# Four-layer graph network: stores from SyncE, the maximum spread by a transpose, merged small VectorE steps, new instruction orders

**Profiler page.** One profiled execution on the slowest core, in us unless ns is written; L12 is line 12 of the kernel. 1 busy time (PEld: TensorE's weight loads), 2 busy tenths in 40 slices (PEclk: granted clock), 3 DMA queues, 4 the chain that ended last, 5 costly groups with the idle time before them and its releaser, 6 DMA issues.

```text
span 516.5 us, 14629 instructions; the slowest of 8 cores (510.5 to 516.5 us)
## 1 busy us (share of the span) xinstructions
PE 488.1 (94%) x6156; PEld 387.0 (75%) x6156; DVE 399.3 (77%) x795; ACT 366.5 (71%) x711; POOL 29.4 (6%) x40
## 2 busy tenths in 40 slices
PE   5999999999999999999999999999999999997890
PEld 2676668645898896686799868756998897997780
DVE  0847826768564888966857685898999999999996
ACT  0543535578948855899833759988897998797774
POOL 1010000000001100010001200011001000000003
PEclk9999999999999999999999999999999999999996
DMA  8952000014002204312000133202203120200003
GB/s 227 279 107 84 1 1 1 0 29 134 5 1 86 80 4 104 42 43 63 1 3 2 41 63 105 84 4 79 84 3 114 56 84 1 86 4 3 3 4 122
DMA packets 18821, 28.91 MB, mean 56 GB/s; under 512 B 5770, under 2 KB 7947, under 8 KB 18756
## 3 DMA queue, kind: packets, MB, share of 16 engines
q1 hardware_dynamic: 16880, 21.68, 15.7%
q0 software_dynamic: 1440, 5.24, 3.0%
q10 hardware_dynamic: 436, 1.05, 0.8%
HBM read 25.76 MB, written 2.21 MB: 54 GB/s over the span
## 4 chain that ended last, share of the span: by engine, by line
PE 62%; DVE 16%; ACT 10%; DMA 5%; issue 4%; POOL 1%; SPq 0%; POOLq 0%; DVEq 0%; ACTq 0%
PE banks L1565 34%; PE banks L1751 14%; ACT tm L1472 6%; PE banks L1600 5%; DMA f_rows<-f_dram 3%; PE banks L1556 3%; PE banks L1786 2%; DVE tm L1194 2%; PE banks L1805 1%; DVE nm L1212 1%; DMA f_dram<-rows 1%; DMA w<-in_L_gnn_mlp_w_dram 1%; DVE moments L1122 1%; DVE regionA L1157 1%; POOL moments L882 1%
## 5 line engine op out<-in xcount | busy, mean ns | idle before, releaser
L1472 ACT ACTIVATE tm<-f_rows,steep 128x512 bf16<-128x512 f32 (+1 forms) x224 | 140.9, 716 | 8.6 <-DMA f_rows<-f_dram 8.0
L1751 PEld LDWEIGHTS banks<-regionB,tm 128*128 128x128 bf16 (+1 forms) x1536 | 51.5, 97 | 6.6 <-issue 3.2
L1751 PE MATMUL banks<-regionB,tm 128*128 128x66 bf16 (+1 forms) x1536 | 53.5, 193 | 2.3 <-DVE tm L1201 1.6
L1201 DVE TENSOR_TENSOR tm<-tm,priorT 128x2048 bf16<-128x2048 bf16 x32 | 39.0, 1223 | 19.5 <-ACT tm L1472 19.5
L1565 PE MATMUL banks<-wx,regionA 128*128 128x256 f32 (+2 forms) x224 | 51.2, 380 | 0.0
L1565 PEld LDWEIGHTS banks<-wx,regionA 128*128 128x128 f32 x224 | 41.7, 189 | 6.8 <-issue 1.0
L882 POOL TENSOR_TENSOR moments<-moments,minus_half 128x4 f32<-128x4 f32 (+1 forms) x17 | 20.7, 1217 | 397.9 <-DVE moments L1128 396.3
L1565 PE MATMUL banks<-regionA 128*128 128x512 f32 x96 | 42.9, 596 | 0.0
L1565 PEld LDWEIGHTS banks<-regionA 128*128 128x128 f32 x96 | 17.8, 190 | 19.3 <-issue 19.1
L1751 PE MATMUL banks<-regionA,tm 128*128 128x66 bf16 (+1 forms) x768 | 26.6, 193 | 2.0 <-DVE tm L1194 1.6
L1751 PEld LDWEIGHTS banks<-regionA,tm 128*128 128x128 bf16 (+1 forms) x768 | 25.2, 97 | 2.6 <-DVE tm L1194 1.8
(11 more groups left out here) (270 smaller groups left out, 1012.0 us busy)
## 6 DMA issues: line engine op xcount, KB each, us to landing
f_rows<-f_dram SPq DMA_DIRECT2D x56, 256.0 KB, 4.0
xTA<-in_xT_dram POOLq DMA_DIRECT2D x3, 512.0 KB, 6.1
xB<-in_x_dram POOLq DMA_DIRECT2D x3, 512.0 KB, 6.2
wx<-in_L_gnn_W_fc_dram SPq DMA_DIRECT2D x2, 512.0 KB, 10.1
tm<-in_adj_dram SPq DMA_DIRECT2D x1, 1024.0 KB, 6.7
out_dram<-tC POOLq DMA_DIRECT2D x2, 512.0 KB, 4.2
w<-in_L_gnn_mlp_w_dram ACTq DMA_DIRECT2D x2, 256.0 KB, 6.1
xTC<-in_xT_dram SPq DMA_DIRECT2D x2, 256.0 KB, 5.8
```

What stands on the lines that cost most here:

```text
L1201: dve.tensor_tensor(x, x, mask, ALU.min).then_inc(L[l].T_ready.sem, 1)
L1472: act.activation(out, f1[:, :], ACT.Relu, scale=STEEP, bias=at(l, r).steep[:, t, h:h + 1]).then_inc(L[l].step_ready.sem, 1)
L1751: last = pe.matmul(out[:, at_t * n:(at_t + 1) * n], w[:, j, t * P:(t + 1) * P], x, start=(at_t == 0 and j == 0 and part == 0), stop=(t == ...
```

**Starting point.**

| measure | value |
| --- | --- |
| median of 3 runs | 518.72 us |
| time of the profiled execution | 518.78 us |
| its span, first to last instruction of the slowest core (core 7) | 516.5 us |
| spans of the eight cores | 510.5 to 516.5 us |
| PE (TensorE matmul) busy | 488.1 us, 94% of the span |
| DVE (VectorE) busy | 399.3 us, 77%, 795 instructions |
| ACT (ScalarE) busy | 366.5 us, 71%, 711 instructions |
| POOL (GpSimd) busy | 29.4 us, 6%, 40 instructions |
| granted TensorE clock, mean of core 7 | 0.992 |

**Reference program.**

```python
def _gat(inp, adj_mask, W, a):              # twice in the first layer, 512 and 256 wide
    h = inp @ W
    f1, f2 = h @ a[:F_, 0], h @ a[F_:, 0]
    e = leaky_relu(f1[:, :, None] + f2[:, None, :], 0.2)
    if adj_mask is not None:
        e = where(adj_mask[None] > 0, e, -9e15)
    return elu(einsum('bij,bjf->bif', softmax(e, axis=2), h))

def _L1_gnn_ref(x, adj, prior, W, a_src, a_dst, beta_tilde, W_out):      # 8 heads of 32
    x_proj = einsum('bnd,hdf->bhnf', x, W)
    e = leaky_relu(e_src[..., :, None] + e_dst[..., None, :], 0.2)
    e = e + softplus(beta_tilde) * log(prior + 1e-6)
    attn = softmax(where(adj > 0, e, neg_inf))
    h = einsum('bhij,bhjf->bhif', attn, x_proj)
    return h.transpose(0, 2, 1, 3).reshape(B, N, D) @ W_out.T

# _L2_gnn_ref, _L3_gnn_ref: 4 heads of 64, leaky_relu, mask, softmax, product with the heads' values, elu

x = _layernorm(x + _L0_gnn_ref(x, adj, ...))
x = _layernorm(x + _L1_gnn_ref(x, adj, adj[None], ...))
x = _layernorm(x + _L2_gnn_ref(x, adj, ...))
x = _layernorm(x + _L3_gnn_ref(x, adj, ...))
```

**Modification.** The diff does the following:

- The stores of graphs 0 to 2 are issued by SyncE instead of GpSimd.
- The first half of the score weights of layers 2 to 4 is written with its sign turned, so that f1's column holds -f1. One subtraction of the maximum over both columns replaces a subtraction and an addition; clipping and scales change sign with it. In layer 4 each product of the set-up is two instructions.
- The maximum is spread by a transpose of a broadcast column instead of a diagonal and a matmul; the step `rows` 2 is gone.
- One reciprocal serves all four tiles of a graph, except for graph 3 in layer 4, which works in halves.
- For graphs 0 to 2 in layer 4 the ELU and residual steps take all four tiles in one instruction.
- The orders of all engines are new, TensorE's banks among them.

The lists of orders are cut to parts of SyncE's and VectorE's and the whole of GpSimd's; ScalarE's and TensorE's are re-ordered in the same manner. The rest of the diff is whole.

```diff
@@ -52,187 +52,183 @@
 SCHEDULE = {
     "sync": """
...
-        3:f1.2.3 3:f1.2.5 3:f1.2.6 3:f1.2.7 1:fw.4 1:f1.4.1 1:f1.4.0 1:f1.4.2 1:f1.4.3 2:fw.4 2:f1.4.0 2:f1.4.3 2:f1.4.2
-        2:f1.4.1 3:store_y.0 3:store_y.1""",
...
+        1:f1.3.0 1:f1.3.1 1:f1.3.3 2:fw.3 2:f1.3.0 2:f1.3.1 2:f1.3.2 0:store_y 2:f1.3.3 3:fw.2 3:f1.2.0 3:f1.2.3
+        3:f1.2.1 3:f1.2.4 3:f1.2.2 3:f1.2.5 3:f1.2.7 3:f1.2.6 1:fw.4 1:f1.4.0 1:f1.4.1 1:f1.4.3 1:f1.4.2 2:fw.4 2:f1.4.3
+        2:f1.4.1 2:f1.4.0 2:f1.4.2 1:store_y 2:store_y 3:store_y.0 3:store_y.1""",
...
     "vector": """
-        0:score_weights.0.0 0:score_weights.0.1 0:adjacency 0:prior_max 0:score_weights.1 0:top.0 0:score.0.0
-        0:score.0.1 0:masks.0 0:masks.1 0:wide_weights.0.0 0:wide_weights.0.1 0:wide_weights.0.2 0:wide_weights.0.3
-        0:pT_sum.0 0:pT_sum.1 0:pT_sum.2 0:den 0:score_weights.2 0:score_weights.3 0:score_weights.4 0:divide.0
...
+        0:adjacency 0:score_weights.0.0 0:score_weights.0.1 0:score_weights.1 0:score_weights.2 0:masks.0 0:top.0
+        0:masks.1 0:score.0.0 0:score.0.1 0:wide_weights.0.0 0:wide_weights.0.1 0:wide_weights.0.2 0:wide_weights.0.3
+        0:pT_sum.0 0:score_weights.3 0:score_weights.4 0:pT_sum.1 0:pT_sum.2 0:prior_max 0:den 0:divide.0 0:fold.0.0
+        0:divide.1 0:centre.2 0:fold.0.1 0:divide.2 0:fold.1.0 0:divide.3 0:fold.1.1 0:fold.2.0 0:fold.3.0 0:fold.2.1
...
-        2:quotient.4.0 3:N.4.3 2:quotient.4.1 3:combine.4.0.0.0 1:stats.4.2 3:combine.4.0.1.0 2:residual3.4.0.0
-        2:residual3.4.1.0 3:combine.4.1.0.0 1:shift.4 2:residual3.4.0.1 3:combine.4.1.1.0 2:residual3.4.1.1 2:stats.4.0
-        2:stats.4.1 3:quotient.4.0 3:combine.4.0.0.1 2:stats.4.2 3:combine.4.0.1.1 3:residual3.4.0.0 3:combine.4.1.0.1
-        2:shift.4 3:combine.4.1.1.1 3:residual3.4.0.1 3:quotient.4.1 3:stats.4.0 3:residual3.4.1.0 3:residual3.4.1.1
...
+        2:quotient.4.0 3:N.4.2 2:quotient.4.1 3:combine.4.0.0.0 3:N.4.3 3:combine.4.0.1.0 1:stats.4.0 2:residual3.4.0.0
+        3:combine.4.1.0.0 1:stats.4.1 3:combine.4.1.1.0 2:residual3.4.0.1 3:quotient.4.0 3:combine.4.0.0.1 1:stats.4.2
+        2:stats.4.0 3:combine.4.0.1.1 2:stats.4.1 3:combine.4.1.0.1 2:stats.4.2 1:shift.4 3:combine.4.1.1.1
+        3:residual3.4.0.0 3:quotient.4.1 3:residual3.4.0.1 2:shift.4 3:residual3.4.1.0 3:stats.4.0 3:residual3.4.1.1
         3:stats.4.1 3:shift.4 3:norm.4""",
...
     "gpsimd": """
-        1:load_x 2:load_x 0:load_res 0:rstd.1 0:rstd.2 3:load_x 1:load_res 1:rstd.1 0:rstd.3 1:rstd.2 0:rstd.4
-        2:load_res 2:rstd.1 3:load_res 3:ones 0:store_y 2:rstd.2 3:rstd.1 1:rstd.3 2:rstd.3 3:rstd.2 3:rstd.3 1:rstd.4
-        2:rstd.4 1:store_y 2:store_y 3:rstd.4.0 3:rstd.4.1""",
+        1:load_x 2:load_x 0:load_res 0:rstd.1 0:rstd.2 3:load_x 1:load_res 1:rstd.1 0:rstd.3 1:rstd.2 2:load_res
+        2:rstd.1 3:ones 3:load_res 0:rstd.4 2:rstd.2 3:rstd.1 1:rstd.3 2:rstd.3 3:rstd.2 3:rstd.3 1:rstd.4 2:rstd.4
+        3:rstd.4.0 3:rstd.4.1""",
 }
 
 
@@ -261,6 +257,11 @@
 def in_halves(l, g):
 
     return l == 4 and g == len(PLACE[0]) - 1
+
+
+def in_one(l, g):
+
+    return l == 4 and g < len(PLACE[0]) - 1
 
 
 def jobs_of(g, step, *at):
@@ -495,7 +496,6 @@
             ly.fr = rows_sb[place % 2][row:row + H, :]
             ly.f1_dram = f1_dram.get((l, place))
             ly.mx = sb(f"mx{name}", [16, 1])
-            ly.dg = sb(f"dg{name}", [16, 8])
             if l in WIDE:
                 ly.M, ly.top = sb(f"M{name}", [P, 1]), sb(f"top{name}", [P, 1])
                 ly.u, ly.v = sb(f"u{name}", [P, NT, 1]), sb(f"v{name}", [P, NT, 1])
@@ -510,8 +510,11 @@
                 ly.parts = [view(st.region[:, 0:n]), view(st.region[:, n:2 * n]),
                             view(st.region[:, 2 * n:2 * n + n // 2].bitcast(BF16))]
                 ly.steep, ly.top = sb(f"steep{name}", [P, NT, H]), sb(f"top{name}", [P, H])
-                ly.z = ly.r = sb(f"z{name}", [P, NT, H])
-            ly.rec = ly.u2 = sb(f"rec{name}", [P, NT, H])
+                ly.zu = sb(f"zu{name}", [P, NT, 2, H])
+                ly.z = ly.r = ly.zu[:, :, 0, :]
+                ly.rec = ly.u2 = ly.zu[:, :, 1, :]
+            if l in WIDE:
+                ly.rec = ly.u2 = sb(f"rec{name}", [P, NT, H])
             if l:
                 moments = sb(f"moments{name}", [P, 11 * NT])
                 ly.bn = tiles(moments[:, 0:6 * NT], NT)
@@ -539,14 +542,14 @@
         f1_slot_loaded = [ctx.enter_context(nc.semaphore(f"f1_slot{k}_loaded")) for k in range(F1_RING)]
         for l, ly in L.items():
             H = HEADS[l]
-            ly.col_steps = signal(f"col_steps{l}_", 4)
+            ly.col_steps = signal(f"col_steps{l}_", 4 if l in WIDE else 3)
             ly.exp_ready = signal(f"exp_ready{l}_", 4 if l == 1 else 3)
             ly.h_ready = signal(f"h_ready{l}_", 8 if l == 0 else 4)
             if l in MULTI:
                 ly.xT_ready = signal(f"xT_ready{l}_", 2)
                 ly.f1_written = Transfers(ctx, nc, f"f1_written{l}", STAGE[l])
                 ly.rows_out = signal(f"rows_out{l}_", 1)
-                ly.row_steps = signal(f"row_steps{l}_", 3)
+                ly.row_steps = signal(f"row_steps{l}_", 2)
             if l != 2:
                 n = KH if l == 0 else 2
                 ly.elu_steps = signal(f"elu_steps{l}_", (3 if l in WIDE else 2) * n)
@@ -558,7 +561,7 @@
             else:
                 ly.step_ready = signal(f"step_ready{l}_", NT * H)
                 ly.T_ready = signal(f"T_ready{l}_", H)
-                ly.head_steps = signal(f"head_steps{l}_", (3 if l == 2 else 2) * H // 2 + 4)
+                ly.head_steps = signal(f"head_steps{l}_", (3 if l == 2 else 2) * H // 2 + 3)
                 ly.product_ready = signal(f"product_ready{l}_", 4 if l == 2 else 2)
                 ly.rest1_ready = signal(f"rest1_ready{l}_", 2)
                 ly.rest2_ready = signal(f"rest2_ready{l}_", 2)
@@ -601,7 +604,7 @@
 
         def quotient_step(l, r, q):
 
-            return head_step(l, HEADS[l] // 2, 2, q) if in_halves(l, r) else head_step(l, HEADS[l] // 2, 2 * q + 2)
+            return head_step(l, HEADS[l] // 2, 2, q) if in_halves(l, r) else head_step(l, HEADS[l] // 2, q + 2)
 
         def heads_done(l, r, h):
 
@@ -641,7 +644,7 @@
             if name == "h":
                 return [(ly.h_ready, at[2] * NT + at[1] + 1)]
             if name == "M":
-                return [(ly.col_steps, 3)]
+                return [(ly.col_steps, 2)]
             if name == "priorT":
                 return [(priorT_made, at[0] + 1)]
             if name == "den":
@@ -694,6 +697,10 @@
         def half(x, q):
 
             return x[:, 2 * q:2 * q + 2, :].rearrange("p t d -> p (t d)")
+
+        def span(x, l, r, q):
+
+            return flat_of(x) if in_one(l, r) else half(x, q)
 
         def flat(x, t):
 
@@ -801,8 +808,16 @@
                     sp.dma_start(f1_rows[f1_slot[r, job]][:, :], at(l, r).f1_dram[h].partition_broadcast(P)).then_inc(
                         f1_slot_loaded[f1_slot[r, job]], 16)
 
-                def store_y(r, half):
-
+                def store_y(r, half=None):
+
+                    if half is None:
+                        if y_stored.last(r):
+                            sp.wait_ge(*y_stored.last(r))
+                        sp.nop(nofuse=True)
+                        sp.wait_ge(L[4].normed.sem, L[4].normed.upto(r, NT))
+                        sp.dma_start(y_out[r].rearrange("(t p) d -> p t d", p=P), C_of(r).t[:, :, :]).then_inc(
+                            y_stored.sem(r), 16)
+                        return
                     sp.nop(nofuse=True)
                     if half == 0:
                         sp.wait_ge(L[4].normed.sem, L[4].normed.upto(r, 2))
@@ -862,15 +877,6 @@
                     gp.wait_ge(*product_done["h", 0].through(r))
                     gp.memset(B_of(r).h_any[:, :, D + 16:D + 17], 1.0).then_inc(const_made, 1)
 
-                def store_y(r):
-
-                    if y_stored.last(r):
-                        gp.wait_ge(*y_stored.last(r))
-                    gp.wait_ge(L[4].normed.sem, L[4].normed.upto(r, NT))
-                    gp.nop(nofuse=True)
-                    gp.dma_start(y_out[r].rearrange("(t p) d -> p t d", p=P), C_of(r).t[:, :, :]).then_inc(
-                        y_stored.sem(r), 16)
-
                 def rstd(r, l, half=None):
 
                     ly, mem = L[l], at(l, r)
@@ -882,7 +888,7 @@
                     gp.tensor_tensor(mem.rstd[:, ts], mem.ve[:, ts], minus_half[:, ts], ALU.pow).then_inc(
                         ly.rstd_ready.sem, 1)
 
-                return {"rstd": rstd, "ones": ones_column, "load_x": load_x, "load_res": load_res, "store_y": store_y}
+                return {"rstd": rstd, "ones": ones_column, "load_x": load_x, "load_res": load_res}
 
             whole_program("gpsimd", steps_of())
 
@@ -906,14 +912,19 @@
                     if first + part:
                         dve.wait_ge(scored.sem, first + 2 * part)
```

(78 more changed lines are left out.)

**Predicted.** TensorE was taken to set the pace from 20 to 380 us, VectorE to be nearly full up to 500 us. VectorE savings of 3.3 us behind 380 us, with orders and stores at 0, took 518.7 to 515.4 us, range 509.5 to 520.5.

**Outcome.** Run time went up by 1.1%.

The changed kernel takes 524.63 us, median of 5 runs (523.36 to 525.03), against 518.99 us before in the same comparison. The ratio is 1.0113, 95% interval 1.0097 to 1.0129: about 5.9 us slower. (Some executions showed a lower granted clock on one die and took longer; all ratios, and the times given as a range, leave them out, while the medians count them.)

The account below looks back on a forecast made before the run.

Parts of the forecast that it names:

- new orders counted as 0: Both stretches: new orders win at most TensorE's idle 2.8 and 7.4 us, can also lose; counted 0, some us each way.
- The other side: Behind 380 us: a step placed too early stops its engine, then TensorE; idle time triples, 530.2 us; slower by over 2%: 0.03.
- The saving on VectorE: Behind 380 us, where VectorE is busy 118.2 of 120 us: less VectorE work counts nearly its full length, 3.3 us.
- The single terms: VectorE behind 380 us: diagonal 1.1 us, subtractions 0.8, reciprocals 1.3 less 0.3 given back, merged residual halves 0.4.
- The stores: At the end, graph 2's store, 0.75 us on GpSimd, lies beside the path, since ScalarE's last normalisation awaits VectorE's shift; 0.

**Why the prediction was wrong.**

Forecast were 515.4 us and a small gain; measured were 524.63 us, 1.13% slower (1.0097 to 1.0129), with the saving by the code as forecast in sign and the cost of the new orders left out.

**The main cause is the new order of the first steps.** Three moved steps, put alone into the kernel before, make it 1.0113 times as long (1.0059 to 1.0167), the same ratio as the whole change, with a wide interval. They are: both halves of the first block's projection together in TensorE's list, the adjacency step first in VectorE's list, and the score weights of the third attention ahead of the first maximum. Taking the first two back in the changed kernel leaves 1.0035 (1.0012 to 1.0057), that is 4.0 us less.

**How it costs.** With the new order TensorE gets two matmuls instead of four before it must wait for the second half of the weights. On four of eight cores it then ran at half pace, at 1.2 GHz instead of 2.4, up to 18 to 21 us: sixteen matmuls and twelve small ones took 15.1 to 16.8 us, against 10.6 on the slowest core before. On the other four it was fast early and waited 3.1 to 4.0 us for score weights. VectorE could begin these only at 21.4 us (core 0), since the adjacency step ahead of them waited for transfers until 19.8; before, they began at 12.5 us (core 7). The two hide each other: with only TensorE's part put back all eight cores wait 3.2 to 4.9 us and the kernel takes 526.2 us. The third move showed when the adjacency step alone was put back (524.0 us, one execution): the slowest core then waits 3.8 us ahead of the first maximum, since VectorE stands 7.8 us before the score weights of the third attention, whose transfer has not landed.

**The step that failed: new orders counted as 0, because TensorE is busy almost everywhere.** The same code in the old orders takes 517.59 us, so the new orders cost 7.0 us where the sum has 0. I read TensorE's 357 busy us of 360 as a limit for what orders can win, gave what they can lose no term, and left the first 20 us out of the sum altogether. But there TensorE had no wait over 0.3 us on any core from its first matmul to 60 us, so a new wait replaces no old one; it is made up only in part much later (TensorE of the slowest core is 7.5 us further behind at 60 us and 4.7 at 500 us). Part of it could have been priced from the kernel before. There the adjacency step needs two transfers, of which the second is issued at 11.39 us and lands 7.7 us later, at 19.1:

```profile
11.39 0.50 SPq L762 DMA_DIRECT2D beta<-in_L_gnn_beta_tilde_dram  x1
...
28.55 3.64 PE L1565 MATMUL banks<-wx,regionC 128*128 128x258 f32 x16
```

The step itself (1.6 us) and the 10.1 us of score weights behind it then end at about 30.8 us, where they had ended at 22.6 us, and TensorE begins the product that needs them at 28.55 us. The slack of 5.9 us was gone in one moved word, and 2.3 us of waiting could be foreseen; the half-paced start could not be read from these rows. The range, 509.5 to 520.5 us, left 5.1 us above the forecast for all this, from no row.

**The other side was named in kind, but in the wrong place.** The prediction's way to a slower kernel was a step placed too early that stops its engine and then TensorE. That is what happened; but I looked for it behind 380 us, where it would have tripled TensorE's idle time. TensorE's idle time there fell: 120 us hold 115.5 busy us, against 112.6 (on the slowest cores, and not quite the same work, since the delay shifts it).

**The saving on VectorE was right in sign and too large.** Forecast were 3.3 us; the changed code in the old orders takes 517.59 against 518.78 us, ratio 0.9972 (0.9949 to 0.9995), which is 1.2 us in the medians and 1.5 by the ratio. The single terms held: behind 380 us five of the diagonal's multiplications (0.21 us each) are gone, five subtractions of 0.17 to 0.19 us stand for ten of 0.16, eight reciprocals for fourteen, and four merged residual instructions of 1.22 us for eight of 0.68; together VectorE has 3.2 us less to do. What failed is that all of it counts at nearly full length. VectorE was busy 118.2 of the 120 us behind 380 us and is now busy 117.6, so part of the saving has become idle time of VectorE; why no more of it reaches the time is not shown.

```profile
380.00:500.00 120.00, 113.68 (x2490) 104.92 (x2487) 117.58 (x225) 100.05 (x193) 7.19 (x6) 0.99 0.12 38
```

That row is the changed code in the old orders (window, its length, busy time of PE, PEld, DVE, ACT and POOL, granted clock, DMA share, GB/s).

**The stores: counted as nothing, and the trace agrees.** With them on SyncE the last shift still is issued behind the second half's statistics (0.15 us at 516.93), and ScalarE's last normalisation starts 0.19 us later, as it did before. No kernel moved the stores alone.

**Still open.** With two of the three moves taken back, the kernel takes 520.16 us, 1.4 us over the kernel before and 2.6 us over the same code in the old orders (3.3 by the ratios). The trace has a wait of 2.9 us on its slowest core ahead of the first maximum. The attempt to remove it moved score weights behind a TensorE step that needs them, cost a wait of 7.7 us instead and took 528.8 to 529.5 us, so the third move could not be told from the orders of the middle.

**What to carry to other kernels.**

Price the first steps of a pipelined kernel by themselves: in each engine's list, what is the first step that waits for transfers, when does the last of them land, and what stands behind it that another engine needs. A busy share near 100% in the middle says nothing of that. When orders of several engines are changed together, moves in one list can pay for moves in another. Taking back one alone can then be worse than either end, as it was here with 526.2 us, against 524.6 with all new orders and 520.2 with two moves taken back: repair them in pairs, or compare whole lists.

**What the hardware showed.**

**A TensorE wait of 3.93 us is followed by half the clock.** On core 0 of the changed kernel TensorE idles 3.93 us to 31.56; the granted clock then reads 0.50, that is 1.2 GHz instead of 2.4:

```profile
28.00:32.00 4.00, 0.44 (x2) 0.35 (x3) 3.83 (x4) 0.05 (x1) 0.00 (x0) 0.97 0.67 114
32.00:34.00 2.00, 2.00 (x6) 1.63 (x5) 1.90 (x4) 0.00 (x0) 0.00 (x0) 0.50 0.27 62
34.00:36.00 2.00, 2.00 (x8) 1.61 (x8) 1.85 (x3) 0.39 (x1) 0.00 (x0) 0.71 0.53 115
```

(Columns: window, its length, busy time of PE, PEld, DVE, ACT and POOL, granted clock, DMA share, GB/s.) So this wait costs more than its length. After the wait of 7.7 us in the run with three moves taken back, four matmuls that take 1.08 us elsewhere took 2.18, and the next four 2.90 instead of 1.88: 2.1 us on top. The Trainium skill, "TensorE: Matmul & The Clock Gate", section "What's actually happening", has the throttled state as the default that activity releases and idleness brings back. The trace agrees: 0.50 behind 3.93 us of idleness. The length of a wait alone did not decide: with the three moves in the kernel before, waits of 2.2 us were followed by half the clock on cores 0, 6 and 7 and not on cores 2, 3, 4 and 5, and with two moves taken back one of 2.95 us was not.

**At the very start the profile's clock column has nothing to show.** On core 7 of the changed kernel it reads 1.00 for the first 20 us, while the matmuls take 1061 ns in the median and 592 ns later:

```profile
0.00:20.00 20.00, 14.57 (x26) 7.03 (x27) 1.53 (x5) 3.47 (x5) 1.91 (x13) 1.00 0.82 250
```

But the trace has no clock record for that core before 19.52 us, and the column counts a stretch without a record as 1.00. The first record, full clock, comes at 19.52 us, and the distance from start to start falls from 853 to 429 ns at 19.75 us. So the half pace of the start is the lower of the two clock levels, 1.2 GHz, as in the rows above. The same page warns, in the section "Seeing it yourself", that such recorded clock events have been observed to be unreliable on trn2; here record and durations agree, and only the stretch ahead of the first record misleads.

**The clock of the start does not rise at the same time on all cores.** In the profiled execution of the changed kernel the first record of full clock stands at 9.3 to 12.4 us on cores 0, 2, 5 and 6, and at 18.0 to 20.5 us on cores 1, 3, 4 and 7. In the five profiled kernels whose first projection is not split (the kernel before, the changed code in the old orders, and three with TensorE's first words put back), it stands at 7.2 to 13.1 us on all cores. In the other two kernels with the split projection it is late on two cores each (19.0 and 20.5 us, 16.7 and 23.3 us). Seven of these eight late cores had a gap of 0.7 to 1.0 us behind the first two matmuls and one a gap of 2.8 us; but cores with gaps of 0.96, 1.11 and 1.21 us were early. What decides between the cores was not tested.
